# Keys in reversed order, one near-bias table per head, every near bias of the exponentials added by VectorE

### What does this kernel compute?

```python
h = einsum('bhid,oi,od->bho', x, weighted_sum, weight)        # 512 image tokens
h = concatenate([h, txt], axis=1)                             # 640 tokens, 256 channels
# attention, 16 heads of 16
scores = einsum('bhqd,bhkd->bhqk', q, k) * scale
scores = scores + rel_bias_table[bucket(key - query)]         # 32 buckets, distances up to 128
h = h + softmax(scores) @ v @ w_proj.T + b_proj               # of layernorm(h)
h = h + spiking_mlp(layernorm(h))                             # 5 steps of a threshold unit
h = h + state_space(layernorm(h))                             # 16 states, softplus, scan over tokens
h = h + ternary_mlp(layernorm(h))                             # ternary weights plus a low-rank term
```

### What was edited?

The keys are kept in reversed token order: each normed tile is multiplied both with the identity and with the reversed identity, and `y_rev` holds the second product. Keys and values are computed from it. With reversed keys the bias of query row p and column x depends on p + x, so that one table serves both directions: it is loaded with one transfer per group from a strip of 32 KB, written once. `bias_k`, `near_pe`, `bias_parts`' use and the splitting of the table into parts go; their space holds `y_rev`, the reversed identity and the third and fourth buffers of the parts. VectorE adds the near bias in all `exp` units. GpSimd's half of the mixing weights goes to VectorE, and the order of loads and of the first query and key matmuls changes.

```diff
         def load_near(sp, g):
-            for p0 in range(0, P, COPIES):
-                sp.dma_start(bias_q[p0:p0 + COPIES, NEAR:NEAR + H * BIAS_PITCH].rearrange(
-                    "p (h x) -> p h x", h=H)[:, g * HG:(g + 1) * HG, 0:NEAR],
-                    near(skew_q, p0, g * HG, 1, HG)).then_inc(near_in[g], 16)
-                sp.dma_start(bias_k[p0:p0 + COPIES, g * DVE_PER_GROUP:(g + 1) * DVE_PER_GROUP, :],
-                             near(skew_k, p0, DVE_HEADS[g * DVE_PER_GROUP], 1, DVE_PER_GROUP))\
-                  .then_inc(near_in[g], 16)
+            rows = bass.AP(strip_dram.tensor, g * HG * STRIP, [[1, P], [STRIP, HG], [1, NEAR]])
+            sp.dma_start(near[:, g * HG:(g + 1) * HG, :], rows).then_inc(near_in[g], 16)
...
         def mix_sync(sp):
-            sp.wait_ge(strips_out, n_strip)
-            for n, skew in enumerate((skew_k, skew_q)):
-                src = strips[:, n * STRIP:(n + 1) * STRIP].unsqueeze(1).to_broadcast([H, COPIES, STRIP])
-                sp.dma_start(skew, src).then_inc(skew_out, 16)
+            for i in range(2, img_tiles):
+                sp.dma_start(xt[:, i, :, :], t["x"][i]).then_inc(x_in[i], 16)
+            sp.wait_ge(skew_out, 16)
+            for g in range(NG):
+                load_near(sp, g)
             for part in range(3):
                 sp.wait_ge(far_spread, (part + 1) * NT)
                 sp.dma_start(far_dram[:, 3 + part * NT:3 + (part + 1) * NT, :], far_p[part])\
                   .then_inc(far_out, 16)
-            sp.wait_ge(skew_out, 32)
-            sp.wait_ge(zeroed, 1 + NG)
-            load_near(sp, 0)
-            for p0 in range(0, P, COPIES):
-                sp.dma_start(near_pe[p0:p0 + COPIES, :, :], near(skew_k, p0, PE_HEADS[0], HG, NG))\
-                  .then_inc(pe_in, 16)
...
+                for c in range(KC):
+                    last = pe.matmul(turn_bank(n)[:, 1, c, :], y_tok[:, i, c * P:(c + 1) * P], reverse,
+                                     start=True, stop=True)
+                last.then_inc(turned, 1)
...
+                act.activation(y_rev[:, :, (NT - 1 - i) * P:(NT - i) * P], turn_bank(n)[:, 1, :, :], ACT.Copy)\
+                   .then_inc(reversed_out, 1)
...
-    FIRST_EXTRA, ABS_AT = 12, 4
+    FIRST_EXTRA, ABS_AT = 8, 2
...
             store(0)
             store(1)
-            for done in parts_out:
+            for done in parts_out[0:2]:
                 sp.wait_ge(done, 16)
             load(0)
+            sp.dma_start(prep["wfc2"][:, :, :], t["wfc2"]).then_inc(fc_in, 16)
+            load(1)
             store(2)
             store(3)
-            load(1)
-            sp.wait_ge(mix["turned"], NT)
+            sp.dma_start(prep["wpj2"][:, :, :], t["wpj2"]).then_inc(pj_in, 16)
+            sp.wait_ge(mix["turned"], 2 * NT)
             sp.dma_start(prep["uT"], t["uT"]).then_inc(prep["rank_in"], 16)
-            prep["load_near"](sp, 1)
-            for dst, src in ((prep["wfc2"][:, :, :], t["wfc2"]), (prep["wpj2"][:, :, :], t["wpj2"])):
-                sp.dma_start(dst, src).then_inc(mix["ternary_in"], 16)
...
                     lhsT = stack[0:ROWS, s, 1, hh, kt * P:(kt + 1) * P]
-                    q0, q1, x0 = near_queries(kt)
-                    add = g * HG + hh in PE_HEADS
-                    for lo, hi in ((a, min(a + 512, tokens)) for a in range(0, tokens, 512)):
...
-                            for part in range(3):
-                                pe.matmul(slot(e)[:, a:z], neg_ident[:, :],
-                                          bias_parts[:, PE_HEADS.index(g * HG + hh), part,
-                                                     x0 + a - q0:x0 + z - q0],
-                                          start=part == 0, stop=False)
...
+                    matmul_wide(pe, slot(e), lhsT, stack[0:ROWS, s, 0, hh, 0:tokens], True, True).then_inc(full, 1)
...
-                    n = DVE_HEADS.index(g * HG + hh)
-                    dve.tensor_tensor(ps, ps, bias_k[:, n, x0:x0 + q1 - q0], ALU.add)\
+                    dve.tensor_tensor(ps, ps, near[:, g * HG + hh, x0:x0 + q1 - q0], ALU.add)\
                        .then_inc(biased, 1)
...
-                if u >= 2:
-                    act.wait_ge(parts_out[u % 2], 16)
-                act.activation(part[:, u % 2, 0, :], pair[u][:, 0:L], ACT.Copy).then_inc(high_done, 1)
+                act.activation(part[u][:, 0, :], pair[u][:, 0:L], ACT.Copy).then_inc(high_done, 1)
...
             act.wait_ge(prep["far_out"], 16 * 4)
-            act.wait_ge(prep["pe_in"], 16 * (P // COPIES))
-            for n in range(3):
-                near_part(n)
```

More of the change, by code:

```diff
@@ L37 @@
 BUCKETS, MAXD = 32, 128
-COPIES = 32
 STRIP = 512
@@ L347, in program @@
             signal(n) for n in ("ident_in", "neg_ident_in", "zeroed", "skew_out", "far_out"))
-        near_in, pe_in = [signal(f"near_in{g}") for g in range(NG)], signal("pe_in")
-        ternary_in, rank_in = signal("ternary_in"), signal("rank_in")
+        near_in, reverse_in = [signal(f"near_in{g}") for g in range(NG)], signal("reverse_in")
+        rank_in = signal("rank_in")
         late_in, wx_in = signal("late_in"), signal("wx_in")
@@ L430, in program, with turn_bank @@
         qk = [(0, 0), (1, 0), (0, 1), (1, 1)]
-        FIRST_TOKENS = 2 * P
+        Q_PIECES = ([(0, 2 * P)], [(2 * P, 4 * P), (4 * P, L)])
+        K_PIECES = ([(0, P), (3 * P, 4 * P)], [(P, 3 * P), (4 * P, L)])
+        FIRST_TILES = 3
+        def turn_bank(n):
+            return psum[:, 512 * MIX_TURNS[n % 2]:512 * MIX_TURNS[n % 2] + 512].rearrange("p (r c t) -> p r c t", r=2, c=KC)
         with nc.Block(no_gpsimd_drain=True) as block:
@@ L437, in _ @@
                 sp.dma_start(wd, t["wd"].unsqueeze(0).to_broadcast([P, ND, E])).then_inc(mix_in, 16)
-                for i in range(img_tiles):
+                for i in range(2):
                     sp.dma_start(xt[:, i, :, :], t["x"][i]).then_inc(x_in[i], 16)
@@ L498, in mix_pe @@
             pe.wait_ge(consts_in, 32)
[L499 to L503, removed]
+            pe.matmul(strip_bank, tab, onehot[:, 0:STRIP], start=True, stop=True).then_inc(strips_full, 1)
+            for c in range(NT):
+                last = pe.matmul(far_bank[:, NT - 1 - c::NT], tab, onehot[:, 2 * STRIP + c::NT],
+                                 start=True, stop=True)
+            last.then_inc(strips_full, 1)
             pe.wait_ge(ident_in, 16)
-            pe.wait_ge(w2_dve, ND // 2 * KC)
-            pe.wait_ge(w2_pool, ND // 2 * KC)
+            pe.wait_ge(reverse_in, 16)
             def turn_next(n):
+                i = order[n]
                 pe.wait_ge(norm.normed, n + 1)
-                turn(pe, y_tok, order[n], n, turns, MIX_TURNS)
+                if n >= 2:
+                    pe.wait_ge(reversed_out, n - 1)
+                for c in range(KC):
+                    last = pe.matmul(turn_bank(n)[:, 0, c, :], y_tok[:, i, c * P:(c + 1) * P], ident[:, :],
+                                     start=True, stop=True, is_transpose=True)
+                last.then_inc(turned, 1)
+                for c in range(KC):
+                    last = pe.matmul(turn_bank(n)[:, 1, c, :], y_tok[:, i, c * P:(c + 1) * P], reverse,
+                                     start=True, stop=True)
+                last.then_inc(turned, 1)
             for n, i in enumerate(order):
@@ L525, in mix_pe, with query_key @@
                     turn_next(n - 2)
-            turn_next(NT - 2)
[L528 to L537, removed]
+            def query_key(u, step):
+                side, c = qk[u]
+                col = side * E + c * P
+                src = y_rev if side else y_ft
+                for lo, hi in (K_PIECES if side else Q_PIECES)[step]:
+                    for k in range(KC):
+                        last = pe.matmul(pair[u][:, lo:hi], wqkv[:, k, col:col + P], src[:, k, lo:hi],
+                                         start=k == 0, stop=k == KC - 1)
+                if step:
+                    last.then_inc(qk_full, 1)
+            turn_next(NT - 2)
             pe.wait_ge(wqkv_ready, 1)
-            pe.wait_ge(turned_out, 1 + FIRST_TOKENS // P)
-            query_key(0, FIRST_TOKENS)
+            pe.wait_ge(turned_out, FIRST_TILES)
+            pe.wait_ge(reversed_out, FIRST_TILES)
+            for u in range(3):
+                query_key(u, 0)
             turn_next(NT - 1)
+            query_key(3, 0)
             pe.wait_ge(turned_out, NT)
-            query_key(FIRST_TOKENS, L)
+            query_key(0, 1)
+            pe.wait_ge(reversed_out, NT)
+            for u in range(1, 4):
+                query_key(u, 1)
         def mix_act(act):
+            act.dma_start(reverse, bass.AP(t["ident"].tensor, (P + 1) * P // 2 - (P - 1), [[1, P], [1, P]]))\
+               .then_inc(reverse_in, 16)
+            act.dma_start(wqkv[:, :, :], t["wqkv"]).then_inc(wqkv_in, 16)
+            act.preload_act_table_set("natural_log_exp_and_others")
+            act.wait_ge(strips_out, 1)
```

(64 more changed lines are left out.)

98 lines of the change are left out of this document (39 added, 59 removed).

### What did one profiled run look like?

How to read it: one execution, slowest core, us unless ns; L and a number is a source line. 1 busy time by engine, 2 the same in 40 slices (tenths; PEclk the granted TensorE clock), 3 DMA queues, 4 the chain that set the end, 5 groups by cost and what they waited for, 6 DMA issues and landing times. The chain is left out here.

```text
span 419.7 us, 3870 instructions; the slowest of 8 cores (413.7 to 419.7 us)
## 1 busy us (share of the span) xinstructions
PE 289.2 (69%) x1168; PEld 152.5 (36%) x1168; DVE 231.0 (55%) x531; ACT 154.3 (37%) x316; POOL 213.1 (51%) x171
## 2 busy tenths in 40 slices
PE   0998204927569976887853999756687668646993
PEld 0577202103112322322212788522232223135882
DVE  0863130938732496693620609956597699766200
ACT  1023033103625443747730323227787344103220
POOL 1980003200608999999994125002588679921240
PEclk9999856557967696998995999959689688996998
DMA  7899957894900071060003000000000000000001
GB/s 236 203 99 122 228 128 210 161 246 126 172 22 1 9 136 20 2 237 2 0 0 105 1 0 2 0 16 9 1 2 0 0 0 1 0 1 0 14 12 31
DMA packets 17631, 26.82 MB, mean 64 GB/s; under 512 B 6364, under 2 KB 13452, under 8 KB 17092
## 3 DMA queue, kind: packets, MB, share of 16 engines
q1 hardware_dynamic: 16804, 25.28, 27.0%
q10 hardware_dynamic: 800, 1.23, 1.2%
HBM read 21.61 MB, written 4.96 MB: 63 GB/s over the span
## 5 line engine op out<-in xcount | busy, mean ns | idle before, releaser
L1269 DVE CUSTOM_DVE_ANT_0 psum<-psum,bias_q 128x640 f32<-128x640 f32 x64 | 52.1, 839 | 37.3 <-PE psum L231 26.6
L1372 ACT ACTIVATE arena<-psum 128x512 f32<-128x512 f32 x60 | 34.7, 596 | 36.5 <-DVE psum L1287 31.6
L231 PE MATMUL psum<-arena 114*128 114x512 bf16 (+1 forms) x128 | 35.0, 375 | 18.8 <-DMA arena<-qk_dram 13.5
L1590 PE MATMUL psum<-bias_q,ident 128*128 128x512 f32 x64 | 38.0, 695 | 9.4 <-POOL bias_q L1492 9.0
L1492 POOL TENSOR_TENSOR bias_q<-bias_q 128x512 f32<-128x512 f32 x31 | 39.7, 1297 | 9.0 <-DVE bias_q L1794 9.0
L1287 DVE TENSOR_TENSOR psum<-psum,bias_k 128x256 f32<-128x256 f32 (+2 forms) x60 | 28.2, 473 | 26.4 <-PE psum L1215 26.3
L213 POOL TENSOR_TENSOR arena<-arena 128x256 f32<-128x256 f32 x32 | 20.9, 654 | 41.5 <-ACT arena L206 41.3
L1794 DVE TENSOR_TENSOR_SCAN bias_q<-psum,bias_k 128x512 f32<-128x512 f32 x32 | 38.0, 1211 | 7.2 <-ACT psum L1667 5.0
L1215 PE MATMUL psum<-arena 114*128 114x512 bf16 (+3 forms) x80 | 30.3, 387 | 12.5 <-DVE small L1269 9.0
L1667 ACT ACTIVATE psum<-arena,a_rep 128x512 f32<-128x512 f32 x32 | 22.1, 694 | 14.4 <-DVE bias_q L1794 12.8
L399 PE MATMUL psum<-ident,y_tok 128*128 128x128 f32 x42 | 9.3, 348 | 25.6 <-PEq L86 9.6
(11 more groups left out here) (167 smaller groups left out, 632.4 us busy)
## 6 DMA issues: line engine op xcount, KB each, us to landing
bias_q<-skew_q SPq DMA_DIRECT2D x16, 192.0 KB, 6.4
bias_k<-skew_k SPq DMA_DIRECT2D x16, 144.0 KB, 6.4
arena<-in_x SPq DMA_DIRECT2D x4, 512.0 KB, 10.7
qk_dram<-arena SPq DMA_DIRECT2D x4, 480.0 KB, 11.1
arena<-qk_dram SPq DMA_DIRECT2D x8, 240.0 KB
arena<-qk_dram SPq DMA_DIRECT2D x8, 160.0 KB
skew_k<-arena SPq DMA_DIRECT2D x1, 1024.0 KB, 13.1
skew_q<-arena SPq DMA_DIRECT2D x1, 1024.0 KB, 23.0
```

Of the source, the lines that this page charges most:

```text
L231: last = pe.matmul(out[:, a:min(a + 512, n)], lhsT, rhs[:, a:min(a + 512, n)], start=start, stop=stop)
L1269: dve.tensor_tensor_reduce(out=slot(e)[:, 0:L], in0=slot(e)[:, 0:L], in1=bias_q[:, w0:w0 + L], scale=1.0, scalar=LOWEST, op0=ALU.add, op1= ...
L1372: act.activation(probs[n % NP][:, 0:tokens], slot(e)[:, 0:tokens], ACT.Exp).then_inc(exp_done, 1)
L1590: last = pe.matmul(sum_banks[c][:, 0:n_out], w["ident"][:, :], states_of(u)[:, at], start=n == 0, stop=n == NS - 1)
```

### What were the times without the change?

| | |
|---|---|
| median of 3 runs | 423.44 us (422.37 to 423.85) |
| profiled execution | 421.48 us, span of core 4 419.7 us |
| spans, even cores | 418.3, 419.3, 419.7, 419.7 us |
| spans, odd cores | 417.8, 415.6, 417.2, 413.7 us |
| busy, of the span | PE 69%, DVE 55%, ACT 37%, POOL 51% |
| DMA in all | 26.82 MB |
| `skew_k`, `skew_q` stores | 1,024 KB each |
| `bias_q` loads | 16 of 192 KB |
| `bias_k` loads | 16 of 144 KB |
| `late<-skew_k` loads | 4 of 192 KB |

### Did it help?

New time over old: 0.972, so faster.

The changed kernel takes 411.15 us (median of 4 runs) against 423.23 us for the kernel before in the same comparison: the ratio is 0.972, with a 95% interval of 0.968 to 0.976. The prediction was 406.5 us, between 397 and 417. The profiled execution took 411.26 us, with a span of 409.4 us on core 3; before it was 419.7 us on core 4. The even cores now span 401.7 to 403.8 us (before 418.3 to 419.7), the odd ones 403.4 to 409.4 us (before 413.7 to 417.8). So the even cores gained 16 to 17 us and the odd ones 6 to 10 us, and the odd ones now set the end.

The account below looks back on a forecast made before the run. The prediction took transfers, not an engine, to bound the kernel up to the first exponential. Its terms, -8 (first score matmul) -8 (late bias) -3 (operands) +2 (exponential phase) = -17 us, gave 406.5 us, between 397 and 417 us.

Parts of the forecast that it names:

- The first score matmul, 8 us earlier: Start of attention: removed transfers, four part buffers and new load order bring the first score matmul from 72.1 to about 64 us.
- 13.55 us wait: Before the first score matmul: ScalarE stands 13.55 us until the first query and key parts have left two shared buffers.
- The bytes: Transfers before attention: 5,120 KB of 26.8 MB removed, two 1,024 KB table stores included, at 150 to 200 GB/s.
- The mixing: Ahead of the first score matmul: ten more fp32 transposes and five larger evictions take 2 to 3 us back.
- The sum: Whole kernel: -8 -8 -3 +2 = -17 us, giving 406.5 us; later stages stay as they are.
- Near tables and operands, 11 us between first score and first exponential: Second group: its bias no longer lands late, 8 us, and some 3 us of waiting for its scores' operands goes.
- The 8.2 us wait: Between first score matmul and first exponential: VectorE waits 8.2 us for the second group's near-bias tables; this was to vanish.
- the 3 us for operands: Before the first exponential: some 3 us of waiting for the operands of the second group's scores goes.
- The exponential phase, 2 us longer: Exponentials: TensorE's lost bias matmuls and VectorE's 20 additions, about 10 us, nearly cancel in one three-slot ring; 2 us charged.
- The other side: Early 3.1 MB of query tables hold the parts, VectorE paces the ring, its 10 us lie bare: 429 us; slower 0.07.

### Why was the prediction right in its direction and too large?

The main cause of the measured outcome is that the second set of near-bias tables, the one for the keys, no longer stands in the DMA queues ahead of the attention operands. Putting these transfers back (16 of 144 KB and four of 192 KB), with the two 1,024 KB stores already back, stretched the way from the first query part to the first exponential from 50.7 to 61.7 us, the mean of the four odd cores, and the kernel from 426.31 to 435.35 us. A second pair of runs, with the tiles of x loaded as in the changed kernel, went from 50.0 to 59.2 us and from 424.47 to 437.38 us. The kernel before takes 61.8 us for that way and the changed one 50.4. That is 11.4 us of the 14.6 us by which the exponentials start earlier, and the later phase gave 5.1 us back. The rebuilt kernels are slower than the kernel before (435.35 against 423.96 us), as their mixing ends 11 to 12 us later than its mixing does; they show what the tables add, and are no copy of the kernel before.

- **The first score matmul, 8 us earlier.** Measured: 72.14 to 65.74 us on the core of the prediction, 6.4 us, and 9.4 us on core 3 (79.97 to 70.60). The size holds. One reason did not: a 13.55 us wait of ScalarE for two shared buffers was counted as part of the stall. In the kernel before it was a wait for the landing of a part store, and the load for the matmul had to wait for that store too; behind this load SyncE waited only 0.5 us for the parts that ScalarE had made late. With two buffers again in the changed kernel, where the wait is 1.4 us, the kernel took 411.85 us against 411.15, and the matmul came 0.1 us later.
- **The bytes.** Two stores of 1,024 KB were counted like the rest. With only them, the wait for them and the near tables in their old places put back, the way between the marks went from 50.2 to 50.7 us on the odd cores, where the mixing ended 10 us later and hid them, and from 45.9 to 49.3 us on the even ones. So the key tables cost most of it, 9 to 11 us on the odd cores; what the stores cost in the kernel before, by making the tables wait, is not isolated.
- **The mixing.** The sum held only a loss here, 2 to 3 us for more transposes and larger evictions. Measured: the first query part came 3.2 us earlier on the odd cores (47.7 to 44.5 us) and 1.4 us later on the even ones. The changed kernel issues the third and fourth tile of x after a load of the role value instead of at the start. With that undone alone the kernel took 416.49 us (ratio to the kernel before 0.981 against 0.972), and the first query part came at 47.2 us on the odd cores. So up to 2.7 of the 3.2 us are this order, which the prediction left out; each time is of one execution, and kernels with the same mixing lie between 44.5 and 46.1 us.
- **Near tables and operands, 11 us between first score and first exponential.** Measured on the core of the prediction: 29.2 to 20.6 us, 8.6 us. The first exponential was put at 82 us and came at 86.36. The 8.2 us wait did vanish; the 3 us for operands were counted on top of it, though they lay under it: TensorE's wait for them ended at 87.8 us, VectorE's wait for the table at 94.7.
- **The exponential phase, 2 us longer.** This is the term that failed most: 5.1 us on the odd cores (130.3 to 135.4), 6.9 us on the core of the prediction (117.3 to 124.2 us, from the first exponential to the start of the last normalization). The prediction let TensorE's saving and VectorE's work nearly cancel. With the 20 units' additions back on TensorE the phase took 131.2 us and the kernel 407.45 us; with these additions left out on both engines 132.0 us and 409.39 us. So the shift to VectorE is worth 3.7 us of loss, and the gain of the change lies ahead of the exponentials.
- **Why they did not cancel.** In the phase of core 3 VectorE was busy 94.79 us instead of 84.31, the 10 us that the prediction had. The bias matmuls had kept TensorE busy 12.3 us there, but without them it was still busy 106.52 instead of 107.25 us, with 679 instead of 783 matmuls: its granted clock was 0.84 instead of 0.93, a larger share of the time at 1.2 of its two levels of 1.2 and 2.4 GHz. Core 3 is the extreme; over the four odd cores the busy time fell from 109.0 to 104.7 us and the clock from 0.92 to 0.86. So TensorE gave back only a part of what it lost. What lowers the clock was not isolated, nor how much of the 5.1 us it makes; the profile shows TensorE waiting more for slots that ScalarE frees, 17.1 us against 5.9 and 2.5 us for the two kinds of score matmuls.

The waits over the phase of core 3 (us in total, times, longest), before:

```profile
ACT arena L1372 <- DVE psum L1287: 31.9, 30, 2.4
...
PE psum L1215 <- ACT arena L1372: 5.9, 8, 2.5
...
PE psum L231 <- ACT arena L1372: 2.5, 4, 1.4
```

and after:

```profile
ACT arena L1348 <- DVE psum L1277: 40.6, 42, 4.4
...
PE psum L230 <- ACT arena L1348: 17.1, 21, 4.7
```

ScalarE waits 8.7 us more for VectorE's additions, and TensorE in turn for ScalarE: all three stand in one ring of three slots.

- **The slowest core.** The sum was made on core 4, an even one. There GpSimd's rounding had ended at 222.0 us, behind the last exponential at 215.6, and its first instruction of the next stage came 9.1 us after the last normalization; now the rounding ends at 198.2 us, 8 us before the last exponential, and that gap is 0.4 us. Core 4 before and after:

```profile
228.05 2.77 POOL L717 TENSOR_TENSOR h<-h,arena 128x256 f32<-128x256 f32 x4 [3.54 <-POOLq L86]
```

```profile
211.43 2.77 POOL L739 TENSOR_TENSOR h<-h,arena 128x256 f32<-128x256 f32 x4 [10.43 <-POOLq L85]
```

So core 4 gained 16.9 us (419.7 to 402.8), as the sum of 17 us had it, but by luck: the start came 15.0 us earlier and not 19, the phase took 6.9 us more and not 2, and 8.7 us that the sum did not have came from GpSimd's end. The odd cores, with five tiles, had no such second bound (on core 3 the gap was 0.4 us before, too), gained less and became the slowest: 12.1 us are left of the 17.
- **The other side.** The prediction's way to a slower kernel was that the early 3.1 MB of near tables hold up the parts and that VectorE becomes the pace. The first did not happen: the loads of the score operands were issued at 53.4 instead of 65.7 us on core 3. The second is half true and cost 4 us, not 10.

### What carries over to other kernels?

Price a removed transfer by the wait that ends last behind it, not by its bytes: here 3 MB of key tables were worth 9 to 11 us on the cores that set the end, and a visible 13.6 us wait hid no more than 0.5 us, because the load that came next waited for the same stores. Rebuilding the old traffic in the new kernel moved other things too, so compare the rebuilt kernels with each other first. When work moves from one engine to another inside a short ring of buffers, do not let the two durations cancel; test the halves of a change apart, as the best kernel of this study (407.45 us) keeps the new tables and the old split of the additions. And make the sum on each kind of core, since the slowest one may change.

### Not expected of the hardware

**An issue can hold its engine for 4 us while another engine's stores are under way.** Three transfers of 1, 16 and 0.1 KB, issued by ScalarE while two stores of 1,024 KB were under way, held it 4.06, 4.13 and 4.12 us, against 0.44 to 0.45 us in the changed kernel, and its own arithmetic started at 35.54 instead of 23.32 us (25.76 us with the same order of x and no stores). The stores had been issued by SyncE, the delay was ScalarE's.

**VectorE's smallest casts can take as long as a GpSimd instruction.** The timeline of core 3 after:

```profile
156.95 2.34 POOL L1130 TENSOR_TENSOR late<-late,wfc 128x1024 f32<-128x1024 f32 x1
157.25 2.08 DVE L1268 CAST mparts<-small 128x20 bf16<-128x20 f32 x1
...
159.37 2.38 POOL L1131 TENSOR_TENSOR wfc<-late 128x1024 f32<-128x1024 f32 x1
159.37 0.18 DVE L1269 TENSOR_TENSOR small<-small,mparts 128x20 f32<-128x20 f32 x1
159.59 2.21 DVE L1270 CAST mparts<-small 128x20 bf16<-128x20 f32 x1
```

Each of these two casts of 20 columns ends as the GpSimd instruction beside it does (157.25 + 2.08 = 159.33); the addition between them starts just when that instruction has ended, and takes 0.18 us. The Trainium skill, page SBUF — State Buffer, section "SBUF: two separate sides", describes a port pair that VectorE and GpSimd share as an exclusive lock held for a whole instruction. Beside GpSimd's TENSOR_TENSOR the trace agrees: on all cores of both kernels the 35 casts that ran beside one ended 0.03 to 0.05 us after it. Beside its TENSOR_SCALAR, which reads one tile, it does not, and the measurement decides. Core 3 after:

```profile
114.50 3.70 POOL L1136 TENSOR_SCALAR late<-late 128x1024 f32<-128x1024 f32 x2 [7.07 <-ACT late L1316]
115.68 0.18 DVE L1268 CAST mparts<-small 128x20 bf16<-128x20 f32 x1
```

and core 3 before:

```profile
167.97 2.81 POOL L1115 TENSOR_SCALAR late<-late 128x1024 f32<-128x1024 f32 x1
168.19 0.91 DVE L1279 CAST mparts<-small 128x20 bf16<-128x20 f32 x1
```

A cast that began in the first 0.9 us of such an instruction of 2.8 us ended 1.1 us after its start, one that began 1.3 us into it took 0.18 us (the row above shows one 1.2 us into a shorter one), and one that began in its last 0.9 us ended with it. All this explains some 2.5 us of the group at 157 us on core 3 and not the difference of the kernels: with TensorE adding again the casts took 8.1 us in the phase of core 3, with VectorE adding 7.6 us, and the former was the faster.

**Fewer matmuls, lower clock.** With 104 matmuls fewer in the phase, TensorE's granted clock fell from 0.93 to 0.84 on core 3, and from 0.92 to 0.86 in the mean of the odd cores; with VectorE relieved as well (additions left out) it was 0.86 on core 3. The wide score matmuls of core 3 took 437 ns instead of 400 to 405.
